# Two SBUF buffers each for the queries, keys and values of a quad of heads

## The diff under test

`qT`, `kT` and `V` get a second buffer each, picked by the parity of the quad. The movers out of PSUM wait for the `scores` or the `pv` of two quads before, not of the quad before. The room comes from the scratch for DMA descriptors, which is set to 2,048 bytes (16 KB before). The orders of the engines, the banks and what frees them stay.

```diff
+        NQ_BUF = 2
-        qT = sb("qT", [P, QC, TOK])
-        kT = sb("kT", [P, QC, TOK])
-        V = sb("V", [P, GROUP, QW])
+        qT = sb("qT", [P, NQ_BUF, QC, TOK])
+        kT = sb("kT", [P, NQ_BUF, QC, TOK])
+        V = sb("V", [P, NQ_BUF, GROUP, QW])
...
             def k_out(g, Q, bank):
                 till.wait_ge("proj_k", NQ * g + Q + 1)
-                if g + Q > 0:
-                    till.wait_ge("scores", NQ * g + Q)
+                if NQ * g + Q >= NQ_BUF:
+                    till.wait_ge("scores", NQ * g + Q + 1 - NQ_BUF)
...
             def q_out(g, Q, bank):
                 till.wait_ge("proj_q", NQ * g + Q + 1)
-                if g + Q > 0:
-                    till.wait_ge("scores", NQ * g + Q)
+                if NQ * g + Q >= NQ_BUF:
+                    till.wait_ge("scores", NQ * g + Q + 1 - NQ_BUF)
...
             def v_out(g, Q, bank):
                 till.wait_ge("proj_v", NQ * g + Q + 1)
-                if g + Q > 0:
-                    till.wait_ge("pv", NQ * g + Q)
+                if NQ * g + Q >= NQ_BUF:
+                    till.wait_ge("pv", NQ * g + Q + 1 - NQ_BUF)
...
-    nc = bacc.Bacc("TRN2", target_bir_lowering=False, num_devices=1)
+    nc = bacc.Bacc("TRN2", target_bir_lowering=False, num_devices=1, dynamic_dma_scratch_size=2048)
```

More of the change, by code:

```diff
@@ L788, in scores @@
                         half = slice(i * HS, (i + 1) * HS)
-                        last = pe.matmul(bank[i][:, h * SEQ:(h + 1) * SEQ], qT[half, c, b * SEQ:(b + 1) * SEQ],
-                                         kT[half, c, b * SEQ:(b + 1) * SEQ], start=True, stop=True)
+                        last = pe.matmul(bank[i][:, h * SEQ:(h + 1) * SEQ], qT[half, Q % NQ_BUF, c, b * SEQ:(b + 1) * SEQ],
+                                         kT[half, Q % NQ_BUF, c, b * SEQ:(b + 1) * SEQ], start=True, stop=True)
                 last.then_inc(sem["scores"], 1)
@@ L801, in pv @@
                     for slot, row in ((0, 0), (1, HS)):
-                        last = pe.matmul(bank[row:row + HS, col:col + SEQ], V[:, b, c * P + row:c * P + row + HS],
+                        last = pe.matmul(bank[row:row + HS, col:col + SEQ], V[:, Q % NQ_BUF, b, c * P + row:c * P + row + HS],
                                          pair_of_slots(Q % 2)[:, :, slot, h, :], start=True, stop=True)
@@ L1620, in k_out @@
                 till.wait_ge("proj_k", NQ * g + Q + 1)
-                if g + Q > 0:
-                    till.wait_ge("scores", NQ * g + Q)
+                if NQ * g + Q >= NQ_BUF:
+                    till.wait_ge("scores", NQ * g + Q + 1 - NQ_BUF)
                 for c in range(QC):
                     i = Q * QC + c
-                    last = dve.tensor_scalar(kT[:, c, :].rearrange("p (b j a) -> p b j a", b=GROUP, j=NB),
+                    last = dve.tensor_scalar(kT[:, Q % NQ_BUF, c, :].rearrange("p (b j a) -> p b j a", b=GROUP, j=NB),
                                              bank[:, c * TOK:(c + 1) * TOK].rearrange("p (b a j) -> p b j a", b=GROUP, j=NB),
@@ L2494, in q_out @@
                 till.wait_ge("proj_q", NQ * g + Q + 1)
-                if g + Q > 0:
-                    till.wait_ge("scores", NQ * g + Q)
-                else:
+                if g + Q == 0:
                     till.wait_ge("bias", 1)
+                if NQ * g + Q >= NQ_BUF:
+                    till.wait_ge("scores", NQ * g + Q + 1 - NQ_BUF)
                 for c in range(QC):
                     i = Q * QC + c
-                    last = act.activation(qT[:, c, :], bank[:, c * TOK:(c + 1) * TOK], ACT.Identity, bias=bq[:, i:i + 1],
+                    last = act.activation(qT[:, Q % NQ_BUF, c, :], bank[:, c * TOK:(c + 1) * TOK], ACT.Identity, bias=bq[:, i:i + 1],
                                           scale=-SCALE0)
@@ L2508, in v_out @@
                 till.wait_ge("proj_v", NQ * g + Q + 1)
-                if g + Q > 0:
-                    till.wait_ge("pv", NQ * g + Q)
-                act.copy(V[:].rearrange("p b n -> p (b n)"), bank[:]).then_inc(sem["v_out"], 1)
+                if NQ * g + Q >= NQ_BUF:
+                    till.wait_ge("pv", NQ * g + Q + 1 - NQ_BUF)
+                act.copy(V[:, Q % NQ_BUF, :, :].rearrange("p b n -> p (b n)"), bank[:]).then_inc(sem["v_out"], 1)
             def exps0(g, m):
```

## The program it belongs to

```python
qh = einsum('btd,hed->bhte', ln(q), Wq)      # 16 heads, e = 64
kh = einsum('btd,hed->bhte', ln(k), Wk)
vh = einsum('btd,hed->bhte', ln(v), Wv)
attn = einsum('bhte,bhse->bhts', qh, kh) + rel_bias[idx]
p = softmax(attn / 8, axis=-1)
out = einsum('bhts,bhse->bhte', p, vh)
x = q + out.transpose(0, 2, 1, 3).reshape(B, T, 1024) @ fc_w.T + fc_b
# ... MLP, then the second block
```

## The kernel as it stood

| what | value |
|---|---|
| median of three runs | 1832.02 us (1831.51 to 1833.58) |
| the profiled execution's span | 1830.8 us |
| TensorE matmuls busy, whole span | 1795.1 us (98%) |
| TensorE matmuls busy from 200 to 1700 us | 1496.82 of 1500.00 us, granted clock 1.00 |
| VectorE, ScalarE, GpSimd busy, whole span | 81%, 84%, 71% |
| TensorE's share of the chain that ended last | 92% |
| loss on TensorE listed as a wait for another engine, 200 to 1700 us | none for matmuls, 10.3 us for weight loads |

### Profiler output for the unedited kernel

How to read it: one execution, slowest core, us unless ns; L and a number is a source line. 1 busy time by engine, 2 the same in 40 slices (tenths; PEclk the granted TensorE clock), 3 DMA queues, 4 the chain that set the end, 5 groups by cost and what they waited for, 6 DMA issues and landing times.

```text
span 1830.8 us, 55279 instructions
## 1 busy us (share of the span) xinstructions
PE 1795.1 (98%) x18702; PEld 1651.9 (90%) x18702; DVE 1489.4 (81%) x6755; ACT 1543.7 (84%) x5586; POOL 1291.8 (71%) x1324
## 2 busy tenths in 40 slices
PE   6999999999999999999999999999999999999997
PEld 5889999999999999999999999999999999999985
DVE  6878888888788888788888788888888888878775
ACT  4788888888888888888888889888889888889874
POOL 3556777767777767777766777766777766777754
PEclk9999999999999999999999999999999999999999
DMA  6444454444445444445444445444445444445432
GB/s 224 128 100 117 118 128 120 123 116 115 121 125 124 120 114 115 125 121 126 122 112 114 127 119 130 120 113 113 128 117 133 118 112 113 122 121 124 103 88 60
DMA packets 238059, 219.11 MB, mean 120 GB/s; under 512 B 48848, under 2 KB 220240, under 8 KB 237776
## 3 DMA queue, kind: packets, MB, share of 16 engines
q1 hardware_dynamic: 237776, 215.57, 46.5%
HBM read 71.29 MB, written 9.96 MB: 44 GB/s over the span
## 4 chain that ended last, share of the span: by engine, by line
PE 92%; DVE 3%; ACT 2%; DMA 1%; issue 1%; POOL 1%; SPq 0%; POOLq 0%; DVEq 0%; ACTq 0%
PE bank L615 11%; PE bank L617 11%; PE bank L616 11%; PE bank L629 9%; PE bank L633 8%; PE bank L630 8%; PE bank L789 7%; PE bank L802 7%; PE bank L914 4%; PE bank L927 3%; PE bank L621 3%; PE bank L625 3%; PE bank L622 3%; PE bank L639 2%; DVE soft L1753 1%
## 5 line engine op out<-in xcount | busy, mean ns | idle before, releaser
L2599 ACT ACTIVATE soft<-soft,row_min 128x128 f32<-128x128 f32 x1024 | 397.3, 393 | 61.1 <-DVE row_min L1753 61.1
L2519 ACT ACTIVATE soft<-soft,row_min 128x128 f32<-128x128 f32 x1024 | 398.7, 393 | 15.7 <-DVE row_min L1645 12.8
L3048 POOL TENSOR_TENSOR soft<-soft,inv_sum 128x512 f32<-128x512 f32 x256 | 271.4, 1061 | 160.3 <-DVE inv_sum L1653 160.3
L238 DVE STREAM_TRANSPOSE turned<-soft 128x512 f32<-128x512 f32 x512 | 342.0, 689 | 11.8 <-POOL soft L3057 4.7
L3057 POOL TENSOR_TENSOR soft<-soft,inv_sum 128x512 f32<-128x512 f32 x256 | 263.9, 1041 | 60.9 <-DVE inv_sum L1762 60.8
L1753 DVE CUSTOM_DVE_ANT_0 soft<-bank,winb 128x128 f32<-128x128 f32 x1024 | 230.5, 284 | 37.5 <-PE bank L914 36.0
L1645 DVE CUSTOM_DVE_ANT_0 soft<-bank,relb 128x128 f32<-128x128 f32 x1024 | 230.0, 282 | 11.5 <-PE bank L802 5.3
L2599 ACT ACTIVATION_READ_ACCUMULATOR soft<-soft,row_min 128x1 f32 x1024 | 195.3, 191 | 0.0
L2519 ACT ACTIVATION_READ_ACCUMULATOR soft<-soft,row_min 128x1 f32 x1024 | 194.3, 190 | 0.0
L789 PE MATMUL bank<-kT,qT 64*128 64x128 f32 x2048 | 148.7, 284 | 3.7 <-DVE kT L1625 0.6
L789 PEld LDWEIGHTS bank<-kT,qT 64*128 64x128 f32 x2048 | 125.1, 187 | 26.3 <-issue 21.2
(11 more groups left out here) (249 smaller groups left out, 6465.8 us busy)
## 6 DMA issues: line engine op xcount, KB each, us to landing
soft<-turned SPq DMA_DIRECT2D x1024, 128.0 KB, 2.7
tokens<-stats_by_row SPq DMA_DIRECT2D x63, 256.0 KB, 3.6
tokens<-in_x SPq DMA_DIRECT2D x32, 256.0 KB, 2.8
raw<-in_x_t SPq DMA_DIRECT2D x32, 256.0 KB, 3.1
x<-in_x SPq DMA_DIRECT2D x32, 256.0 KB, 2.8
out<-gate SPq DMA_DIRECT2D x63, 128.0 KB, 2.6
tokens<-in_ctx SPq DMA_DIRECT2D x31, 256.0 KB, 2.8
raw<-in_ctx_t SPq DMA_DIRECT2D x31, 256.0 KB, 2.7
```

The lines of the kernel that those rows point to most:

```text
L238: return eng.transpose(turned[:, slot, :, s % 2, :, :].rearrange("p j h b -> p h j b"), soft[:, s, :, :].rearrange("p h (j a) -> p h j a", ...
L2519: last = act.activation(soft[:, s, h, :], soft[:, s, h, :], ACT.Exp, bias=row_min[:, s, h:h + 1], scale=-1.0, accum_out=row_sum[:, s, h:h ...
L2599: last = act.activation(soft[:, s, h, :], soft[:, s, h, :], ACT.Exp, bias=row_min[:, s, h:h + 1], scale=-1.0, accum_out=row_sum[:, s, h:h ...
L3048: pool.tensor_tensor(soft[:, m % NS0, :, :], soft[:, m % NS0, :, :], inv_sum[:, m % NS0, :].unsqueeze(2).broadcast_to([P, QUAD, SEQ]), ALU ...
```

## Expected

The prediction took TensorE to bound the kernel: 0.19 us times about 28 rounds is 5.3 us, less small gaps elsewhere, taken as 5 us, giving 1827.0 us, with a range of 1822.5 to 1831.5 us.

## Measured

Change in run time: -0.23%.

| | before | after |
|---|---|---|
| median of 11 runs each | 1832.28 us (1829.48 to 1833.58) | 1827.84 us (1825.40 to 1829.05) |
| ratio, 95% interval | | 0.9977 (0.9970 to 0.9985) |
| profiled span | 1830.8 us | 1825.2 us |

The kernel became 0.23% faster, 4.2 us by the ratio (2.7 to 5.5 us by its interval). The forecast was 1827.0 us.

The account below looks back on a forecast made before the run.

Parts of the forecast that it names:

- TensorE bounds the kernel, and the waits taken from the other engines are worth nothing by themselves: 200 to 1700 us: matmuls busy 1496.82 of 1500 us; waits of 23.7 us (VectorE) and 16.9 us (ScalarE) worth nothing themselves.
- At one place in each round the waits reach TensorE, for 0.12 + 0.07 = 0.19 us: Before quad 1's scores, after one pv: scores start 0.12 us late and take 0.07 us longer, 0.19 us a round.
- 0.19 us times about 28 rounds is 5.3 us, less what small gaps elsewhere take back: 5 us: Sum over the kernel: 0.19 us in about 28 rounds, 5.3 us, less small gaps elsewhere, taken as 5 us saved.
- The other scores and the values show no such wait: Scores other than quad 1's, and the values: no such wait reaches TensorE there; no size given.
- The smaller scratch should cost nothing: DMA descriptor scratch: making it smaller costs nothing, as transfers are issued from SyncE's hardware queue.
- Another move out of PSUM may come late by 0.2 to 0.3 us in each round: about 1835 us: Strongest opposing case: shifted VectorE and ScalarE orders delay another PSUM move 0.2 to 0.3 us a round; no own chance given.

## Looking back

### Why the prediction was right, and which term was a little off

**The main cause.** The kernel is faster (1832.28 to 1827.84 us, 4.4 us by the medians; ratio 0.9977, 4.2 us) because one gap on TensorE closed, once in a round of the loop. In a round TensorE makes the scores of the first of four quads of heads (quad 0), then a `pv`, the weighted sum of values, of 1.02 us, then the scores of quad 1. With one buffer the keys and queries of quad 1 could not leave PSUM until the scores of quad 0 were done. The two moves started about 0.12 us after that, took 0.84 to 0.88 us, and the start of the scores followed 0.14 us after the last of them; together that is 0.12 us longer than the `pv`, and the late scores took 0.07 us more. From the start of the last `pv` matmul to the start of the first scores matmul 0.391 us passed before and 0.203 us after, in 25 rounds: 25 x 0.188 = 4.7 us. With two buffers in use and the old wait put back for the keys and queries of quad 1 alone, the kernel took 1831.13 us (ratio 0.9997, 0.9988 to 1.0006); with the wait relaxed for them alone it took 1827.13 us (ratio 0.9976, 0.9965 to 0.9986), both beside 1831.48 us of the kernel before. These two runs settle it.

**"TensorE bounds the kernel, and the waits taken from the other engines are worth nothing by themselves."** Right. Waits of 23.7 us on VectorE and 16.9 us on ScalarE were listed before the two moves, 40.6 us together, and the gain is a tenth of that. With the queries' wait alone relaxed, ScalarE's 16.9 us disappeared and TensorE's stretch from 200 to 1700 us stayed at 1500.7 us (1500.15 us before); 23.3 us of waiting stood before ScalarE's next PSUM move in its place. The Trainium skill, Perfetto Trace Analysis, section Optimization Strategies, gives the general advice for a matmul engine that is idle waiting: optimize "those engines that are blocking the critical path". The trace agrees with that order of things: beside 40.6 us of waits on the other engines, only the 4.7 us that TensorE felt were won.

**"At one place in each round the waits reach TensorE, for 0.12 + 0.07 = 0.19 us."** Right in place and in size: the gap fell by 0.188 us. It could be read beforehand only because the chain that ended last shows when pieces start. The list of waits from 200 to 1700 us names none for a matmul; for weight loads it names 10.1 us (5.4 + 4.5 + 0.2 us, where the table of the kernel before has 10.3 us), none of it at this place. It put the loss down to "issue", time in which the engine waited for nothing that the profile shows, in an idle time of 0.33 us before the weight load, where 0.17 us stands in places without a wait. Nor does the busy share tell it in full: the matmuls' busy time rose by 2.8 us where 4.7 us were won at this place.

**"0.19 us times about 28 rounds is 5.3 us, less what small gaps elsewhere take back: 5 us."** This is the term that was a little off. The list of waits counted 25 from 200 to 1700 us, and nothing stood behind the three more; the loop has 26 rounds, and the gap was there in 25 of them. In the first the same step took 0.746 us before and 0.749 us after, as the keys' move comes late there for another reason: it starts at 174.52 us in the trace before without idle time ahead of it, when VectorE is through with its earlier work. Groups outside the loop follow orders of their own, and in them the two scores with one `pv` between do not occur. So the term is 4.7 us. The 0.3 us to be given back came from no row, and nothing was seen to be given back; that taking it off brought the sum nearer to 4.7 us is chance. Between the same two matmuls 5.27 us were saved in all, 0.57 us more than this gap explains. That rest is not explained and need not be real, as the kernel with the old waits and the new tiles, with the same gap as before, differed from the kernel before by 1.2 us in the same stretch.

**"The other scores and the values show no such wait."** Right: with quad 1 alone relaxed, and values and three of four quads waiting as before, the whole gain was there.

**"The smaller scratch should cost nothing."** Right as far as it can be measured: with the new tiles and the new scratch but all the old waits, the ratio was 1.0002 (0.9993 to 1.0010). The profile shows the data transfers of both kernels in one hardware queue, 237,776 packets, and all that it lists are issued by SyncE. The Trainium skill, DMA: Bandwidth & Descriptors, section Terms, has descriptors written to rings in SBUF only where software generates them. The ratio agrees with that.

**"Another move out of PSUM may come late by 0.2 to 0.3 us in each round: about 1835 us."** It did not happen. Waits did reappear on ScalarE and VectorE, before their work on the `pv` result (23.2 and 9.2 us), but TensorE did not pay for them: none of its other kinds of step between two matmuls grew by more than 0.24 us in total.

**The two profiled executions' other differences are not needed for the gain.** The spans differ by 5.6 us, more than the medians. At the start the kernel before had 3.4 us at a granted clock of 0.5 (1.2 GHz), from 24.1 us on, after TensorE had stood idle for 1.9 us (21.0 to 22.9 us); in the kernel after that idle time was 1.0 us and the clock stayed at 1.0. None of the other profiled executions had that stretch at 0.5. Up to the same matmul 35 us in, the kernel before took 35.0 us, the one after 33.3 us, and the kernel with the old waits 32.8 us. At the end the one before had 3.4 us at 0.5, the one after and the one with the old waits 6.8 us, in the last 30 us, before a last stretch at 0.5 that each has. The old-waits kernel differs from the kernel before in both and has the same time within 0.1%, so these differences belong to single executions or cancel; no run separates the two.

### What to carry to other kernels

A second buffer pays only at the place where the engine that bounds the kernel comes for the data too soon: find two uses of one buffer with little work between them on that engine, and compare that work with the refill, its start and the hand-over included (here 1.02 us against 0.12 + 0.88 + 0.14 us). Where the bounding engine is 99% busy, read its gaps from the start times of its own instructions or from the chain, not from the list of waits, and multiply by the places where the neighbourhood really occurs. If room were short, the second buffer would be needed for keys and queries only: with quad 1's keys and queries relaxed and the values waiting as before the whole gain was there. Relaxing the keys alone closed half of the gap (0.391 to 0.294 us), relaxing the queries alone none of it (0.392 us).

### What the runs showed of the hardware that was not expected

The hand-over to TensorE took longer from VectorE than from ScalarE: from the recorded end of the last move to the start of the scores, 0.146 us after VectorE's keys (kernel before; 0.147 us with the queries alone relaxed) and 0.100 us after ScalarE's queries (with the keys alone relaxed), each the same in 25 rounds to 0.002 us. At this scale it matters: it was nearly half of the 0.097 us by which the gap fell when the keys were freed. The order of TensorE's two waits does not suggest it, as it waits for the queries first and the keys second. Whether it lies in the engine or in how the end of each operation is recorded, these runs do not tell.
